# Two attention stages store undivided values and softmax sums; the layer norm stages divide

## The diff under test

The attentions no longer divide. ACT copies the whole `acc` bank to SBUF (`copy_acc`), once a head, between two exponentials of the next head: in the causal attention ahead of block 7 of 9, in the full one ahead of block 10 of 16. DVE's reciprocal and multiplication go. SP stores the values with their query blocks in the order in which `acc` holds them (four DMAs as before) and the sums to a new array `den` (one more). `norm1` and `mlp` load `den` once, transpose it on PE, take one reciprocal of 128x512, read `z_t` in the stored order (`row_block`), and multiply each tile of 128x512 by its heads' reciprocals on DVE ahead of the residual addition. The numbers of banks stay. The edits in `mlp` mirror those shown of `norm1`, with `up[0]` as the bank for the sums and two `zn` buffers.

```diff
-def attend(nc, stage, causal, ident, tri, scr, z_t):
+def attend(nc, stage, causal, ident, tri, scr, z_t, den):
...
-        rden = s.sb("rden", [P, 2 * P])
-        zt = [s.sb(f"zt{i}", [P, 2, P]) for i in range(2)]
+        acc_sb = [s.sb(f"acc_sb{i}", [P, HALF]) for i in range(2)]
...
-                sp.wait_ge(z_done, n + 1)
-                rows = z_t[n // H, n % H * DK:(n % H + 1) * DK, :].rearrange("d (j s) -> d j s", s=P)
+                sp.wait_ge(acc_copied, n + 1)
+                rows = z_t[n // H, n % H * DK:(n % H + 1) * DK, :].rearrange("d (r x) -> r d x", r=HPG)
                 for r in range(HPG):
-                    first, second = query_blocks(r)
-                    sp.dma_start(rows[:, first:second + 1:second - first, :], zt[n % 2][r * DK:(r + 1) * DK, :, :])\
-                      .then_inc(z_out[n % 2], 16)
+                    sp.dma_start(rows[r, :, :], acc_sb[n % 2][r * DK:(r + 1) * DK, 0:2 * P]).then_inc(z_out[n % 2], 16)
+                sp.dma_start(den[n, :].rearrange("(r x) -> r x", r=HPG), acc_sb[n % 2][0:P:DK, 2 * P:]).then_inc(z_out[n % 2], 16)
...
-                    wait(pe, z_done, n - 1)
+                    wait(pe, acc_copied, n - 1)
...
+            def copy_acc(n):
+                act.wait_ge(av_done, HALVES * (n + 1))
+                wait(act, z_out[n % 2], 16 * (HPG + 1) * (n // 2))
+                act.activation(acc_sb[n % 2][:, :], acc[n % 2][:, :], ACT.Copy).then_inc(acc_copied, 1)
+
             act.wait_ge(ready, READY)
             for n in range(HEADS):
                 for k in range(NE):
+                    if k == half_end[0] + 2 and n:
+                        copy_acc(n - 1)
                     exps(n, k)
+            copy_acc(HEADS - 1)
...
-            def outputs(n):
-
-                dve.wait_ge(av_done, HALVES * (n + 1))
-                wait(dve, z_done, n)
-                dve.reciprocal(rden[:, :], acc[n % 2][:, 2 * P:]).then_inc(rden_done, 1)
-                dve.wait_ge(rden_done, n + 1)
-                wait(dve, z_out[n % 2], 16 * HPG * (n // 2))
-                dve.tensor_tensor(zt[n % 2][:, :, :].rearrange("p a s -> p (a s)"), acc[n % 2][:, 0:2 * P], rden[:, :], ALU.mult)\
-                   .then_inc(z_done, 1)
...
-                if n:
-                    outputs(n - 1)
-            outputs(HEADS - 1)
...
+def row_block(c, causal):
+
+    r, a = (min(c, NC - 1 - c), c // HPG) if causal else (c % HPG, c // HPG)
+    return slice((2 * r + a) * P, (2 * r + a + 1) * P)
...
-                sp.dma_start(z[c][:, :, :], z_t[b, :, c * P:(c + 1) * P].rearrange("(g p) s -> p g s", p=P))\
+                sp.dma_start(z[c][:, :, :], z_t[b, :, row_block(c, True)].rearrange("(g p) s -> p g s", p=P))\
...
+            sp.dma_start(den_sb[:, :], den).then_inc(den_in, 16)
...
+            def reciprocals():
+                dve.wait_ge(den_turned, 1)
+                dve.reciprocal(rden[:, :, :], den_rows[:, :].rearrange("p (c h) -> p c h", c=NC)).then_inc(rden_done, 1)
...
-                dve.scalar_tensor_tensor(y[i][:, :], z_rows[i][:, :], keep0[:, n, :],
+                dve.tensor_tensor(zn[i][:, :].rearrange("p (h k) -> p h k", h=H), z_rows[i][:, :].rearrange("p (h k) -> p h k", h=H),
+                                  rden[:, c, b * H:(b + 1) * H].unsqueeze(2).broadcast_to([P, H, DK]), ALU.mult).then_inc(zn_done, 1)
+                dve.wait_ge(zn_done, n + 1)
+                dve.scalar_tensor_tensor(y[i][:, :], zn[i][:, :], keep0[:, n, :],
                                          x[c][:, :], ALU.mult, ALU.add).then_inc(y_done, 1)
...
+            reciprocals()
...
+            def turn_den():
+                pe.wait_ge(den_in, 16)
+                for c in range(NC):
+                    last = pe.transpose(den_rows[:, c * B * H:(c + 1) * B * H], den_sb[:, row_block(c, True)],
+                                        ident[0:B * H, 0:B * H])
+                last.then_inc(den_turned, 1)
...
-                wait(pe, y_done, n - R + 1)
+                wait(pe, zn_done, n - R + 1)
...
+            turn_den()
```

More of the change, by code:

```diff
@@ L466, in attend @@
         av_done = s.sem("av_done")
-        rden_done = s.sem("rden_done")
-        z_done = s.sem("z_done")
+        acc_copied = s.sem("acc_copied")
         z_out = [s.sem(f"z_out{i}") for i in range(2)]
@@ L558, in _ @@
             for i in range(2):
-                sp.wait_ge(z_out[i], 16 * HPG * HEADS // 2)
+                sp.wait_ge(z_out[i], 16 * (HPG + 1) * HEADS // 2)
         @block.tensor
@@ L826, in tile_after, with norm1 @@
     return None if isinstance(b, int) and b == B - 1 else (b + 1, c + ahead - NC)
-def norm1(nc, stage, ident, x_rows, z_t, g_row, b_row, keep0, keep1, x1_rows, x1t, key_mask):
+def norm1(nc, stage, ident, x_rows, z_t, den, g_row, b_row, keep0, keep1, x1_rows, x1t, key_mask):
     with ExitStack() as ctx:
@@ L850, in norm1 @@
         z_rows = [s.bank(f"z_rows{i}") for i in range(R)]
+        den_sb = s.sb("den", [B * H, S])
+        den_rows = s.bank("den_rows")
+        rden = s.sb("rden", [P, NC, B * H])
+        zn = [s.sb(f"zn{i}", [P, D]) for i in range(R)]
         consts_in, ready = s.sem("consts_in"), s.sem("ready")
@@ L860, in norm1 @@
         z_turned = s.sem("z_turned")
+        den_in, den_turned, rden_done, zn_done = (s.sem(n) for n in ("den_in", "den_turned", "rden_done", "zn_done"))
         passed = s.sem("passed")
@@ L955, in _ @@
             dve.wait_ge(consts_in, 32)
+            reciprocals()
+            dve.wait_ge(rden_done, 1)
             mask0(0, 0)
@@ L1066, in _, with mlp @@
             batches(pe, batch)
-def mlp(nc, stage, ident, x1_rows, z_t, keep0, keep1, gains, w1, b1, w2, b2, x3_rows):
+def mlp(nc, stage, ident, x1_rows, z_t, den, keep0, keep1, gains, w1, b1, w2, b2, x3_rows):
     with ExitStack() as ctx:
@@ L1099, in mlp @@
         z_rows = [s.bank(f"z_rows{i}") for i in range(2)]
+        den_sb = s.sb("den", [B * H, S])
+        rden = s.sb("rden", [P, NC, B * H])
+        zn = [s.sb(f"zn{i}", [P, D]) for i in range(2)]
         consts_in, w_in, w_split_hi, w_split = (s.sem(n) for n in ("consts_in", "w_in", "w_split_hi", "w_split"))
@@ L1141, in load @@
                 sp.dma_start(x1[t][:, :], x1_rows[b, c * P:(c + 1) * P, :]).then_inc(xz_in[t], 16)
-                sp.dma_start(z[t][:, :, :], z_t[b, :, c * P:(c + 1) * P].rearrange("(g p) s -> p g s", p=P))\
+                sp.dma_start(z[t][:, :, :], z_t[b, :, row_block(c, False)].rearrange("(g p) s -> p g s", p=P))\
                   .then_inc(xz_in[t], 16)
@@ L1183, in _, with reciprocals @@
         def _(dve):
+            def reciprocals():
+                dve.wait_ge(den_turned, 1)
+                dve.reciprocal(rden[:, :, :], up[0][:, :].rearrange("p (c h) -> p c h", c=NC)).then_inc(rden_done, 1)
             def sum2(b, h, t):
@@ L1187, in sum2 @@
                 dve.wait_ge(z_turned, n + 1)
+                dve.tensor_tensor(zn[t % 2][:, :].rearrange("p (h k) -> p h k", h=H), z_rows[t % 2][:, :].rearrange("p (h k) -> p h k", h=H),
+                                  rden[:, R * h + t, b * H:(b + 1) * H].unsqueeze(2).broadcast_to([P, H, DK]), ALU.mult)\
+                   .then_inc(zn_done, 1)
+                dve.wait_ge(zn_done, n + 1)
                 wait(dve, norm_done[0], n - R + 1)
-                dve.scalar_tensor_tensor(y[0][t][:, :], z_rows[t % 2][:, :], keep1[:, n, :],
+                dve.scalar_tensor_tensor(y[0][t][:, :], zn[t % 2][:, :], keep1[:, n, :],
                                          x1[t][:, :], ALU.mult, ALU.add).then_inc(y_done[0], 1)
@@ L1380, in _, with turn_den @@
         def _(pe):
+            def turn_den():
+                pe.wait_ge(den_in, 16)
+                for c in range(NC):
+                    last = pe.transpose(up[0][:, c * B * H:(c + 1) * B * H], den_sb[:, row_block(c, False)],
+                                        ident[0:B * H, 0:B * H])
+                last.then_inc(den_turned, 1)
             def turn_z(b, h, t):
@@ L1383, in turn_z @@
                 pe.wait_ge(xz_in[t], 32 * (2 * b + h + 1))
-                wait(pe, y_done[0], n - 1)
+                wait(pe, zn_done, n - 1)
                 for d in range(ND):
@@ L1400, in up_block @@
                     pe.wait_ge(w_split, 1)
+                    pe.wait_ge(rden_done, 1)
                     pe.wait_ge(x2t_hi, number(b, h, R))
@@ L1720, in build @@
            scratch("v_heads", [B * H, P, NC * DK]), scratch("len_mask", [B * H, S]))
-    z_t = scratch("z_t", [B, D, S])
+    z_t, den = scratch("z_t", [B, D, S]), scratch("den", [B * H, S])
     x1_rows, x1t = scratch("x1_rows", [B, S, D]), scratch("x1t", [B, D, S])
@@ L1737, in build @@
         project(nc, "proj1", xt, xt, None, wq1, wk1, wv1, sel, iota, scr)
-        attend(nc, "self", True, ident_sb, tri, scr, z_t)
-        norm1(nc, "norm1", ident_sb, x, z_t, g1, s1, keep0, keep1, x1_rows, x1t, key_mask)
+        attend(nc, "self", True, ident_sb, tri, scr, z_t, den)
```

(5 more changed lines are left out.)

## The computation

```python
def _mha(x, kv, Wq, Wk, Wv, mask, causal):      # Q, K, V = projections times mask
    energy = jnp.einsum('bhsk,bhtk->bhst', Q, K)
    lengths = jnp.sum(energy[:, :, 0, :] != 0, axis=-1)
    energy = jnp.where(cols >= lengths, -jnp.inf, energy)
    if causal:
        energy = jnp.where(cols[None, :] > cols[:, None], -jnp.inf, energy)
    score = softmax(energy / sqrt(dk))
    out = jnp.einsum('bhst,bhtk->bhsk', score, V) * m
...
z = _mha(x, x, Wq1, Wk1, Wv1, mask0, causal=True)
x1 = _layernorm(x + z, ln1_g, ln1_b)
z = _mha(x1, context, Wq2, Wk2, Wv2, mask1, causal=False)
x2 = _layernorm(x1 + z, ln2_g, ln2_b)
z = jnp.maximum(x2 @ fc1_w.T + fc1_b, 0.0) * mask0
z = (z @ fc2_w.T + fc2_b) * mask0
x3 = _layernorm(x2 + z, ln3_g, ln3_b)
...
weights = jax.nn.softmax(jnp.einsum('brd,bfd->brf', x3, ctx), axis=-1)
out = x3 + jnp.einsum('brf,bfd->brd', weights, ctx)
```

## The kernel as it stood

| | before |
|---|---|
| time, median of 3 | 3218.58 us (3214.4 to 3224.22) |
| the profiled execution | 3225.54 us, span 3223.7 us |
| mean granted TensorE clock | 0.939 of full speed |
| busy: PE, DVE, ACT, POOL | 2864.3, 2087.8, 1267.4, 1413.7 us |
| 290 to 900 us (causal attention): PE, DVE, ACT | 563.70, 494.26, 286.17 of 610 us |
| 1540 to 2500 us (full attention): PE, DVE, ACT | 945.88, 751.03, 549.82 of 960 us |
| 2500 to 2800 us (most of mlp): PE, DVE | 241.95, 223.70 of 300 us |

### Its profile

The page is one execution under the profiler, slowest core; times in us unless marked ns, Lnnn a source line. Parts: engine busy times, 40 slices in busy tenths (PEclk is TensorE's granted clock), DMA queues, the critical chain, the costliest instruction groups (busy, mean ns, idle before and its releaser), DMA issues. The chain is left out here.

```text
span 3223.7 us, 53348 instructions
## 1 busy us (share of the span) xinstructions
PE 2864.3 (89%) x20480; PEld 1991.7 (62%) x20480; DVE 2087.8 (65%) x3335; ACT 1267.4 (39%) x2369; POOL 1413.7 (44%) x1292
## 2 busy tenths in 40 slices
PE   7997999999993338997999999999998699799999
PEld 6886666666662227885555555555554577578777
DVE  5342788888874335443788788787885688534443
ACT  1221444554543321111555555555555234222222
POOL 0000577777772210000778787787787344200000
PEclk9999899999995559997999999999999799899999
DMA  6554344433338975653222222222221422222210
GB/s 250 184 210 150 102 111 112 110 109 107 107 85 175 170 171 200 224 206 116 66 77 71 67 79 69 70 77 68 76 71 34 146 96 89 92 98 92 92 40 33
DMA packets 248893, 362.71 MB, mean 113 GB/s; under 512 B 37792, under 2 KB 152608, under 8 KB 248640
## 3 DMA queue, kind: packets, MB, share of 16 engines
q1 hardware_dynamic: 248640, 359.29, 38.3%
HBM read 223.35 MB, written 134.76 MB: 111 GB/s over the span
## 5 line engine op out<-in xcount | busy, mean ns | idle before, releaser
L701 ACT ACTIVATE cross_weights<-cross_et 128x512 f32<-128x512 f32 x1024 | 556.6, 596 | 433.0 <-PE cross_et L587 393.4
L763 DVE TENSOR_REDUCE cross_shift<-cross_mx 128x1 f32<-128x1024 f32 x512 | 608.9, 1218 | 33.6 <-PE cross_mx L570 28.4
L732 POOL TENSOR_TENSOR cross_chain<-cross_chain,cross_weights 128x1024 f32<-128x1024 f32 x192 | 454.1, 2397 | 0.0
L701 ACT ACTIVATE self_weights<-self_et 128x512 f32<-128x512 f32 x576 | 316.4, 595 | 344.7 <-PE self_et L587 338.0
L587 PE MATMUL cross_et<-cross_q_stack,cross_k_stack 99*128 99x512 f32 x1024 | 434.1, 450 | 5.8 <-ACT cross_weights L701 2.9
L732 POOL TENSOR_TENSOR cross_chain<-cross_weights 128x1024 f32<-128x1024 f32 x128 | 311.8, 2436 | 219.1 <-ACT cross_weights L701 219.1
L759 DVE CUSTOM_DVE_ANT_0 self_mx<-self_mx,self_tri 128x128 f32<-128x128 f32 (+7 forms) x512 | 374.3, 776 | 23.5 <-PE self_mx L570 17.6
L570 PE MATMUL cross_mx<-cross_k_stack,cross_q_stack 97*128 97x512 f32 x1024 | 342.4, 417 | 19.1 <-DMA cross_k_stack<-len_mask 17.6
L587 PEld LDWEIGHTS cross_et<-cross_q_stack,cross_k_stack 99*128 99x128 f32 x1024 | 191.7, 187 | 231.8 <-ACT cross_weights L701 219.7
L722 POOL TENSOR_TENSOR self_pair<-self_weights 128x896 f32<-128x896 f32 (+3 forms) x256 | 328.3, 1304 | 0.0
L570 PE MATMUL self_mx<-self_k_stack,self_q_stack 97*128 97x512 f32 (+3 forms) x768 | 230.9, 383 | 37.3 <-DVE self_shift L759 19.7
(11 more groups left out here) (182 smaller groups left out, 4946.1 us busy)
## 6 DMA issues: line engine op xcount, KB each, us to landing
self_k_stack<-k_split SPq DMA_DIRECT2D x192, 128.0 KB
self_q_stack<-q_split SPq DMA_DIRECT2D x192, 128.0 KB
cross_k_stack<-k_split SPq DMA_DIRECT2D x192, 128.0 KB
cross_q_stack<-q_split SPq DMA_DIRECT2D x192, 128.0 KB
proj_raw<-in_xt SPq DMA_DIRECT2D x16, 1024.0 KB, 8.5
v_heads<-proj_v_batch SPq DMA_DIRECT2D x8, 2048.0 KB, 8.3
q_split<-proj_stage0hi SPq DMA_DIRECT2D x16, 512.0 KB, 3.9
q_split<-proj_stage0lo SPq DMA_DIRECT2D x16, 512.0 KB, 4.8
```

Of the source, the lines that this page charges most:

```text
L701: act.activation(pt[n % 2][buffer][:, at:at + width], et[m % E_BANKS][:, 0:width], ACT.Exp, scale=SCALE)\
L732: pool.tensor_tensor(chain[n % 2][c][:, :], so_far[:, :], pt[n % 2][i][:, :], ALU.add).then_inc(sum_done, 1)
L763: dve.tensor_reduce(out, scores(n, j, 0, S), AX.X, ALU.max, negate=True).then_inc(mx_read, 1)
```

## Timing with the edit

New time over old: 1.0109, so slower.

| | before | after |
|---|---|---|
| time, median | 3218.4 us (4 runs) | 3251.36 us (4 runs, 3249.83 to 3263.21) |
| ratio | | 1.0109, 95% interval 1.0081 to 1.0137 |
| the profiled execution | 3225.54 us | 3250.71 us, span 3249.0 us |
| causal attention | 656.6 us | 633.0 us |
| norm1 and second projection | 535.0 us | 537.5 us |

The kernel got slower by 1.1%. A stage is counted here from its first event to the first of the next: the first weight load for `self_mx`, the first load of `norm_x`, the first weight load for `cross_mx`, the first load of `mlp_x`, the first load of `last_x`, the end. The stage differences, with 0.5 us ahead of the first, add up to the 25.3 us between the two profiled spans; the profiled execution of before was itself some 7 us above its median, so the medians stand 33 us apart.

A forecast was written before the change was run, and what follows sets the result against it. PE was taken to be held by saturated ACT in the full attention and by late DVE in the causal one. 3218.6 + 37 - 24 + 2 + 10 - 3 = about 3240 us, range 3208 to 3262 us.

The forecast's parts named there:

- Causal attention, 24 us less: Causal attention: PE's 0.58 us wait for DVE goes; the next exponential allows about 0.38 us, 24 us over 64 heads.
- the wait of 0.58 us: Causal attention: PE waits 0.58 us for DVE's late reduction of the next score tile; claimed to go.
- Full attention, 37 us more: Full attention: ACT's 0.574 us copy among eight exponentials delays PE by as much, unrecovered; 37 us over 64 heads.
- norm1, 2 us more: norm1: waits for its stores and hides nearly all of DVE's added multiplications and reciprocal; 2 us more.
- mlp, 10 us more with the start: mlp: DVE busy 224 of 300 us; the extra 22 us lie partly on its path, 10 us with the start.
- The ends of the two attentions, 3 us less: Ends of the causal and full attentions: claimed to get shorter by 3 us together.
- The rival: Causal attention: DVE's 2.17 us a head give back 0.9, 58 us; near 3198 us. Faster by over 0.3%: chance 0.2.

## Looking back

### Why the prediction was right, and where only by luck

The main cause first. The kernel got slower because the division moved into `mlp`, where DVE's added work lands on the path, and most of what DVE was freed of in the full attention was worth nothing: mlp grew by 29.8 us, from 285.3 to 315.1, and with the multiplication there left out it took 288.5 us. The second loss, 15.8 us, is ACT's copy in the full attention: with the copy two exponentials earlier, where ACT idles, that stage took 986.7 us, as long as before the change (988.0). Against these stands a gain of 23.6 us in the causal attention, where PE had waited for DVE; with the new form in the causal part alone the kernel was faster than before, ratio 0.9925 (0.9898 to 0.9952).

The prediction said 3240 us, slower; measured were 3251.36 us, a ratio of 1.0109. Direction and range held, but two terms were off by amounts that largely cancelled: the full attention by 21 us too much, mlp by 20 us too little. That the sum of 22 us came near the 25 us between the two profiled executions is luck.

- **Causal attention, 24 us less, by PE's wait for DVE with 0.38 us a head of it free to go.** Right: 23.6 us between the traces (0.37 us a head), 21.6 in the run with that part alone, and the row of the wait of 0.58 us is gone. The next bound was the one named, the exponential that the following block needs: PE waits 0.22 us for it now. The prediction gave no row for its 0.38; these two waits differ by 0.36. The copy, said to be free there, was not tested by itself and is within this number.
- **Full attention, 37 us more, because ACT was said to be saturated by eight exponentials in 4.66 us and a copy of 0.574 us to delay PE by as much.** The direction was right, the size twice too large: 15.8 us. The step that failed is the reading of a merged row. ACT's operations, shown 0.60 us long, start 0.47 to 0.49 us apart when they lie ready; they stood 0.58 apart in the mean, 0.49 inside a pair and 0.70 from pair to pair, because each pair waits until PE has refilled its two banks. So the loop of two banks had a gap of about 0.2 us on ACT's side, the copy filled it, and only 0.26 us appeared. A second copy at the same place, with the gap used up, cost 0.48 us a head, in one execution. The Trainium skill ("ScalarE: Activation LUTs", What ACT_TABLE_LOAD costs) gives about 93 ns of overlap between back-to-back operations; the rows here show 0.11 to 0.13 us. That what DVE no longer does gives back nothing in this stage was right: with the copy out of the way it took 942.1 us from the first head to the last, before the change 941.9.
- **norm1, 2 us more, hidden behind its stores.** The two traces fit: 2.5 us for norm1 and the projection together. But this stretch took 530 to 564 us in the six profiled runs with the new norm1, so a difference of a few us there is not shown either way.
- **mlp, 10 us more with the start, as DVE was busy 224 of 300 us and would hide over half of 22 us.** Wrong by a factor of three: 29.8 us. The step that failed is the discount: the share of busy time was an average over a stage with two phases. Toward the end of the first matrix product DVE was busy 3.70 and 3.93 of 4 us already before the change (2602 to 2610 us), and PE's second product waits for its last result; most slack lies elsewhere (DVE busy 1.78 of 4 us at 2618 to 2622 us). So of the 29.8 us, 22.4 are in the steady part of the stage (from the first to the last step of the first matrix product), where DVE was busy 21.3 us more and its idle time stayed at 40 to 41 us: nothing was hidden. 7.1 are at the start, 3.4 of them still there without the multiplication. Two things belong to the term that the prediction left out. First, the residual addition lost its PSUM input and met POOL's additions: 1223 ns in place of 750, 15 us of DVE's time, of which 6.6 came back from another operation that had met POOL before; with the multiplication's result written back to PSUM, mlp was 8.1 us shorter. Second, PE waited longer for the hidden values (16.2 us in place of 4.6), and the granted clock fell at all seven turns from one half batch to the next, where it had fallen at two: over the steady part it was 0.90 in place of 0.97, and PE was busy 13.2 us more with the same matrix products. How the 22.4 us divide between DVE's own time and PE's lower clock is not isolated; without the multiplication both were gone (226.8 us for the steady part against 227.3 before the change, clock 0.98).
- **The ends of the two attentions, 3 us less.** About right: behind the last head the causal attention took 24.3 us in place of 24.7, the full one 33.0 in place of 34.3.
- **The rival, that the causal attention would give back 58 us and carry the kernel to 3198 us,** did not come: it gave 23.6.

### What to carry to other kernels

An operation moved off one engine must be priced at its new place by the phase it lands in, not by the stage's average: look at the engine's busy time in stretches of a few us, and at what the next engine waits for there. Before inserting work into a producer-consumer loop over two buffers, take the start-to-start distance of its operations from rows that are not merged; the loop may have a gap that hides part of it, and an idle time just before the loop may hide all of it (here moving the copy by two positions was worth 17 us). Where PE comes to wait longer at a regular place, look at the granted clock behind it as well: its own work may take longer too. When a new intermediate goes to SBUF, check whether its reader now has two SBUF inputs while POOL works.

### What the runs showed of the hardware

- A DVE addition of 128x512 with both tensors in SBUF took 0.75 us with POOL free and 1.78 us when it began 0.05 us behind a POOL addition of 1.29 us; with one input in PSUM it took 751 ns in the mean over 32, with POOL as busy as before.
- ACT operations on 128x512 of PSUM, each shown 0.60 us long, started 0.47 to 0.49 us apart when nothing held them, and one more of them in such a run cost 0.48 us a head.
- In `mlp`, at the turns where PE waited at most 0.7 us for the hidden values, the granted clock fell at two of seven; with waits of about 2.3 us there it fell at all seven, to its lower level (1.2 GHz).
- The stretch of norm1 and projection, at 186 GB/s in the mean, took between 530 and 564 us in kernels whose code is the same there, while each other stage repeated within about 4 us; the median of the kernel before was 3218 us in four runs beside the changed kernel and 3237 us in 27 runs of the series of experiments.
